# Causal attention: one head at a time with stacked halves, or two heads side by side in groups of four key tiles

## What was changed

Two heads are worked on at once, one in partitions 0 to 63 and one in 64 to 127. A step is one key tile of both heads: three products of 64 rows for each head (high by high, low by high, high by low) and one with ones that subtracts the maxima. The steps go in groups of four: first all products whose operands lie in 64 rows (scores, and the first pass for the maxima, with high parts only), then the four steps' products with the values, then the units that use the whole array (projections, values, transposed maxima, output). All but the value products share a ring of three pairs of PSUM banks. The totals are spread over 64 partitions by a product with ones, inverted on VectorE and multiplied into z ahead of the output product, which then takes both heads at once. GpSimd sets the probabilities of later keys on the diagonal to zero by a select, ahead of its adds. The values are projected pair by pair, and the copies of high parts and of a head's values by DMA are gone. The loops are unrolled.

```diff
-        PR = 4
-        LEAD = 2
-        PAIRS = [(qc, j) for qc in range(NC) for j in range(2 * qc + 2)]
+        NP = H // 2
+        PR = 6
+        RING = 3
+        PER = TC
+        STEP = [(hp, qc, kt) for hp in range(NP) for qc in range(NC) for kt in range((qc + 1) * TC)]
+        MAXIMA = [8, 6, 6, 8, 8] + [PER] * (GROUPS - 10) + [0] * 5
...
+            def room_for(unit):            # PE
+            n = AT[unit]
+            if n >= RING:
+                wait_freed(nc.tensor, UNIT[n - RING])
+            return unit_both[n % RING]
...
-                nc.tensor.matmul(bank_m[:, q0:C], k_both[p][:, kt], q_hi[p][:, at], start=True, stop=False)
-                last = nc.tensor.matmul(bank_m[:, q0:C], k_hi[p][0:MR, kt], q_lo[p][0:MR, at],
-                                        start=False, stop=not diagonal)
+                for n, (left, right) in enumerate(((k_hi[p], q_hi), (k_lo[p], q_hi), (k_hi[p], q_lo))):
+                    for m in range(2):
+                        nc.tensor.matmul(to[:, m, q0:C], left[HALF[m], keys], right[HALF[m], at],
+                                         start=n == 0, stop=False)
+                for m in range(2):
+                    last = nc.tensor.matmul(to[:, m, q0:C], ones_r[HALF[m], :], max_rows[HALF[m], at],
+                                            start=False, stop=True)
...
+                for m in range(2):
+                    last = nc.tensor.matmul(to[:, m, 0:n], q_hi[HALF[m], i * P:(i + 1) * P],
+                                            k_hi[hp % 2][HALF[m], c * C:c * C + n], start=True, stop=not diagonal)
...
+                for m in range(2):
+                    last = nc.tensor.matmul(out_bank[HALF[m], q0:C], v_pair[hp % 2][:, kt, HALF[m]],
+                                            prob[:, s % PR, m, q0:C], start=kt == 0, stop=kt == (qc + 1) * TC - 1)
...
-                for j in range(TC):
-                    last = nc.tensor.matmul(sum_bank[:, j:j + 1], acc[:, qc % 2, j * P:(j + 1) * P], sh.ones[:, 0:1],
-                                            start=True, stop=True)
+                for m in range(2):
+                    last = nc.tensor.matmul(side_bank[HALF[m], :], sh.ones[:, 0:W], acc[:, g % 2, m, :],
+                                            start=True, stop=True)
...
+            for k in range(GROUPS):
+                for unit in rows_phase(k):
+                    fill(unit)
+                if k - 1 in ENDS:
+                    total(ENDS.index(k - 1))
+                for s in range(k * PER, (k + 1) * PER):
+                    weigh(s)
+                for unit in whole_phase(k):
+                    fill(unit)
...
+                    # ACT, exponentials(s)
+                    act.wait_ge(weighted, s - PR + 1)
+                    act.wait_ge(summed, sums_of(s - PR))
+                nc.scalar.activation(prob[:, s % PR, :, q0:C], unit_both[n % RING][:, :, q0:C], ACT.Exp, scale=SCALE)\
...
+                # DVE
+                nc.vector.tensor_reduce(part_max[:, :, i, c], unit_both[n % RING][:, :, 0:cols], AX_X, ALU.max)\
+                    .then_inc(unit_freed[n % RING], 1)
...
+            def scale(g):
+                dve.wait_ge(totalled, g + 1)
+                nc.vector.reciprocal(inv[:, :], side_bank).then_inc(inv_done, 1)
+                dve.wait_ge(inv_done, g + 1)
+                dve.wait_ge(z_copied, g + 1)
+                nc.vector.tensor_tensor(z[:, g % 2, :], z[:, g % 2, :], inv[:, :], ALU.mult).then_inc(scaled, 1)
...
+            def hide_later(s):             # POOL
+                hp, qc, kt = STEP[s]
+                q0 = first_column(qc, kt)
+                block = prob[:, s % PR, :, q0:q0 + P]
+                pool.wait_ge(exp_done, s + 1)
+                nc.gpsimd.affine_select(out=block, in_=block, compare_op=ALU.is_ge, fill=0.0, base=0,
+                                        pattern=[[0, 2], [1, P]], channel_multiplier=-1).then_inc(hidden_later, 1)
...
+                if kt == qc * TC:
+                    for later in range(s, s + TC):
+                        hide_later(later)
...
+                    pool.wait_ge(summed, s)
+                    nc.gpsimd.tensor_tensor(sums, sums, prob[:, s % PR, :, q0:C], ALU.add).then_inc(summed, 1)
```

More of the change, by code:

```diff
@@ L1166, in _ @@
                 multiply(n)
[L1169 to L1188, removed]
 def load_heads_start(sp, a, sh):
     for m, name in enumerate(("b_K", "b_Q", "b_V")):
[L1194 to L1197, removed]
+        sp.dma_start(sh.bias_rows[:, m * P:(m + 1) * P],
+                     a["L1_attn_" + name].rearrange("(n two) d -> n (two d)", two=2)).then_inc(sh.bias_loaded, 16)
+    for m, name in enumerate(("W_K", "W_Q", "W_V")):
+        sp.dma_start(sh.w_heads[:, m, :, :], a["L1_attn_" + name].rearrange("h m d -> m h d"))\
+            .then_inc(sh.heads_loaded, 16)
 def attention1(nc, a, sh, out):
@@ L1237, in attention1 @@
[L1237 to L1279, removed]
@@ new lines, in attention1 @@
+        STEPS = len(STEP)
+        GROUPS = STEPS // PER
+        LAPS = GROUPS // NP
+        CHUNK_LAST = [s for s in range(STEPS) if STEP[s][2] == (STEP[s][1] + 1) * TC - 1]
+        ENDS = [s // PER for s in CHUNK_LAST]
+        TILES = [("maximum", hp, (i, b)) for hp in range(NP) for i in range(T) for b in range(i // TC + 1)]
+        MAXIMA = [8, 6, 6, 8, 8] + [PER] * (GROUPS - 10) + [0] * 5
+        STARTING = [[("turn", 0, 1), ("project", 0, 2), ("value", 0, 1)],
+                    [("value", 0, 2)],
+                    [("turn", 0, 2), ("project", 0, 3), ("mix", 0, 0)],
+                    [("value", 0, 3), ("project", 1, 0)]]
@@ new lines, in attention1, with rows_phase @@
+        WHOLE = [[("turn", 0, 2), ("value", 0, 3)],
+                 [("mix", -1, 3)],
+                 [("mix", 0, 0)],
+                 [("project", 1, 0)],
+                 [("turn", 0, 3), ("project", 1, 1)],
+                 [("mix", 0, 1), ("value", 1, 0)],
+                 [("turn", 1, 0), ("project", 1, 2)],
+                 [("mix", 0, 2), ("value", 1, 1)],
+                 [("turn", 1, 1), ("value", 1, 2)],
+                 [("project", 1, 3)]]
+        def rows_phase(k):
+            units = []
+            first = TC + sum(MAXIMA[:k])
+            for j in range(PER):
+                units.append(("scores", k * PER + j, None))
+                units += TILES[first + MAXIMA[k] * j // PER:first + MAXIMA[k] * (j + 1) // PER]
+            return units
@@ new lines, in whole_phase @@
+        def whole_phase(k):
+            if k < len(STARTING):
+                return STARTING[k]
+            return [(kind, k // LAPS + ahead, c) for kind, ahead, c in WHOLE[k % LAPS] if k // LAPS + ahead < NP]
+        BEFORE = [("project", 0, 0), ("project", 0, 1)] + TILES[0:TC] + [("value", 0, 0), ("turn", 0, 0)]
+        LAST = [("mix", NP - 1, NC - 1)]
+        UNIT = BEFORE + [u for k in range(GROUPS) for u in rows_phase(k) + whole_phase(k)] + LAST
+        AT = {u: n for n, u in enumerate(UNIT)}
@@ L1287, in attention1, with nth @@
+        FREED = {}
+        for r in range(RING):
+            for count, u in enumerate(u for u in UNIT[r::RING] if u[0] != "scores"):
+                FREED[u] = count + 1
+        def nth(kind, hp, c):
+            return hp * NC + c
+        wo = sb("wo", [P, NP, D])
+        bias = sb("bias", [P, 3, NP])
         row_o = sb("row_o", [P, D])
-        q_hi = [sb(f"q_hi{n}", [P, S], F32R) for n in range(2)]
-        k_both = [sb(f"k_both{n}", [P, S], F32R) for n in range(2)]
-        q_lo = [sb(f"q_lo{n}", [P, S], F32R) for n in range(2)]
+        q_hi = sb("q_hi", [P, S], F32R)
@@ L1291, in attention1 @@
+        q_lo = sb("q_lo", [P, S], F32R)
         k_hi = [sb(f"k_hi{n}", [P, S], F32R) for n in range(2)]
[L1292 to L1296, removed]
-        prob = sb("prob1", [P, PR, 2, C])
[L1298 to L1301, removed]
@@ L1302, in attention1 @@
-        own_tile = sb("own_tile", [TC, TC, P])
-        inv = sb("inv", [P, TC])
+        k_lo = [sb(f"k_lo{n}", [P, S], F32R) for n in range(2)]
+        max_rows = sb("max_rows", [P, S], F32R)
+        v_pair = [sb(f"v_pair{n}", [P, T, P]) for n in range(2)]
+        causal = sb("causal", [P, 2, P], BF16)
+        ident_b = sb("ident_b", [P, 2, P], BF16)
+        ones_r = sb("ones_r", [P, P], F32R)
+        prob = sb("prob1", [P, PR, 2, C])
+        acc = sb("acc", [P, 2, 2, C])
+        z = sb("z", [P, 2, C])
@@ L1371, in v_units, with first_column @@
[L1371 to L1379, removed]
+        unit_both = [sh.psum[:, 2 * r:2 * r + 2, :] for r in range(RING)]
+        out_bank = bank[2 * RING]
+        side_bank = bank[2 * RING + 1]
+        block = ctx.enter_context(nc.Block())
+        def first_column(qc, kt):
+            return max(0, kt * P - qc * C)
@@ L1418, in _ @@
-            for c in range(NC):
-                double_high(H - 1, (H - 1) % 2, c)
+            sp.dma_start(row_o[:, :], a["L1_attn_b_O"].partition_broadcast(P)).then_inc(row_loaded, 16)
```

(149 more changed lines are left out.)

487 lines of the change are left out of this document (139 added, 348 removed).

## The computation

```python
def _L1_attn_ref(x, W_Q, W_K, W_V, W_O, b_Q, b_K, b_V, b_O):      # x: (1, 2048, 128)
    q = jnp.einsum('bsm,hmd->bshd', x, W_Q) + b_Q                  # W_Q: (16, 128, 64)
    k = jnp.einsum('bsm,hmd->bshd', x, W_K) + b_K
    v = jnp.einsum('bsm,hmd->bshd', x, W_V) + b_V
    scores = jnp.einsum('bqhd,bkhd->bhqk', q, k) / jnp.sqrt(jnp.float32(D_HEAD))
    causal = jnp.tril(jnp.ones((seq, seq), dtype=bool))
    scores = jnp.where(causal, scores, jnp.float32(-jnp.inf))
    pattern = jax.nn.softmax(scores, axis=-1)
    z = jnp.einsum('bhqk,bkhd->bqhd', pattern, v)
    return jnp.einsum('bqhd,hdm->bqm', z, W_O) + b_O               # W_O: (16, 64, 128)

# the end of the reference
xn = _layernorm(x, axis=-1)
s = _L1_attn_ref(xn, ...)
g = _silu(_L1_ffn_ref(xn, ...))
return x + s * g
```

## Baseline

| | |
|---|---|
| median of three runs | 1723.64 us |
| profiled execution, its span | 1727.34 us, 1725.5 us |
| TensorE busy in the span | 1590.3 us (92%) |
| VectorE, ScalarE, GpSimd busy | 1095.6, 791.7, 677.9 us |
| chain that ended last | TensorE 53%, the largest line L1553 (values product) with 15% |
| TensorE line L1508 (maxima product) | 640 products, 265.6 us busy, 431 ns mean |
| adds into the output (L1752, DVE), first and last start | 731.7 us, 1721.0 us |

### One profiled run, no edit

One profiled execution on the slowest core, in us unless ns is written; L12 is line 12 of the kernel. 1 busy time (PEld: TensorE's weight loads), 2 busy tenths in 40 slices (PEclk: granted clock), 3 DMA queues, 4 the chain that ended last, 5 costly groups with the idle time before them and its releaser, 6 DMA issues.

```text
span 1725.5 us, 28813 instructions
## 1 busy us (share of the span) xinstructions
PE 1590.3 (92%) x9367; PEld 807.6 (47%) x9367; DVE 1095.6 (63%) x2298; ACT 791.7 (46%) x1224; POOL 677.9 (39%) x626
## 2 busy tenths in 40 slices
PE   4478899999999577999999999999999999999998
PEld 2458422222222243555555555555555555555554
DVE  5745688888888644555656655656566656556542
ACT  1024577777777524434434434434434433443433
POOL 1000000400000101275575575566566566566577
PEclk9588899999999889999999999999999999999999
DMA  4100011000000002101101101101100100100100
GB/s 162 61 0 1 32 55 64 21 2 1 1 2 1 15 1 52 51 1 39 38 13 25 38 14 24 38 14 24 38 20 18 38 24 14 38 26 12 37 1 25
DMA packets 32251, 46.64 MB, mean 27 GB/s; under 512 B 10544, under 2 KB 19760, under 8 KB 30640
## 3 DMA queue, kind: packets, MB, share of 16 engines
q1 hardware_dynamic: 32176, 45.64, 9.0%
HBM read 15.22 MB, written 5.24 MB: 12 GB/s over the span
## 4 chain that ended last, share of the span: by engine, by line
PE 53%; ACT 3%; DVE 3%; POOL 2%; issue 2%; ACTq 0%; DVEq 0%; POOLq 0%
PE psum L1553 15%; PE psum L1508 10%; PE psum L1535 8%; PE psum L1536 7%; PE psum L1573 3%; PE psum L1561 2%; PE psum L1498 2%; PE psum L1484 1%; DVE q_lo L1716 1%; ACT k_both L1652 1%; ACT prob L1671 1%; PE psum L1511 1%; PE psum L1540 1%; POOL acc L1462 1%; POOL acc L1465 1%
## 5 line engine op out<-in xcount | busy, mean ns | idle before, releaser
L1729 DVE TENSOR_REDUCE part_max<-psum 128x1 f32<-128x512 f32 (+3 forms) x640 | 384.7, 610 | 292.0 <-PE psum L1508 182.5
L1671 ACT ACTIVATE prob<-psum 128x1024 f32<-128x1024 f32 x320 | 300.7, 940 | 536.4 <-PE psum L1536 298.6
L1462 POOL TENSOR_TENSOR acc<-acc,prob 128x512 f32<-128x512 f32 (+1 forms) x256 | 292.2, 1141 | 176.8 <-ACT prob L1671 168.3
L409 DVE TENSOR_SCALAR w<-psum 128x512 f32<-128x512 f32 x512 | 328.0, 686 | 50.3 <-PE psum L321 36.1
L381 ACT ACTIVATE w<-psum 128x512 f32<-128x512 f32 x512 | 278.4, 596 | 102.6 <-PE psum L321 102.5
L1553 PE MATMUL psum<-prob,v_head 128*64 128x512 f32 (+3 forms) x1280 | 316.9, 556 | 0.5 <-ACT prob L1671 0.5
L1508 PE MATMUL psum<-k_both,q_hi 128*128 128x512 f32 (+3 forms) x640 | 265.6, 431 | 17.2 <-DVE part_max L1729 9.6
L1535 PE MATMUL psum<-q_hi,k_both 128*128 128x512 f32 (+3 forms) x640 | 281.4, 440 | 0.0
L338 PE MATMUL psum<-w,v_cols 128*32 128x512 f32 x2048 | 273.4, 607 | 0.0
L1465 POOL TENSOR_TENSOR acc<-acc,prob 128x512 f32<-128x512 f32 (+2 forms) x256 | 262.0, 1023 | 20.1
L1536 PE MATMUL psum<-q_lo,k_hi 68*128 68x512 f32 (+3 forms) x640 | 234.7, 367 | 0.0
(11 more groups left out here) (248 smaller groups left out, 1482.1 us busy)
## 6 DMA issues: line engine op xcount, KB each, us to landing
k_hi<-k_both SPq DMA_DIRECT2D x64, 128.0 KB, 2.2
q_hi<-q_hi SPq DMA_DIRECT2D x64, 128.0 KB, 2.2
v_head<-v_all SPq DMA_DIRECT2D x16, 512.0 KB, 3.0
parts_dram<-parts SPq DMA_DIRECT2D x4, 1024.0 KB, 4.7
q_rows<-parts_dram SPq DMA_DIRECT2D x32, 128.0 KB
k_rows<-parts_dram SPq DMA_DIRECT2D x32, 128.0 KB
x<-in_L_attn_x SPq DMA_DIRECT2D x4, 256.0 KB, 4.1
mask<-in_L_ffn_attention_mask SPq DMA_DIRECT2D x1, 1024.0 KB, 6.1
```

The source lines that it names most:

```text
L409: nc.vector.tensor_scalar(w[:, s % WR, 2 * m + 1, :], pair_bank[n % RING][1], 0.0, None, ALU.max)\
L1462: nc.gpsimd.tensor_tensor(sums[:, q0:C], sums[:, q0:C], pair[:, 0, q0:C], ALU.add)\
L1671: nc.scalar.activation(prob[:, n % PR, :, q0:C], st_slot[n % 2][:, :, q0:C], ACT.Exp, scale=SCALE)\
L1729: nc.vector.tensor_reduce(part_max[:, i, c:c + 1], src[:, 0:n], AX_X, ALU.max)\
```

## A guess before measuring

It took TensorE to bound the kernel from about 645 us on. Pairs falling from 126 to 110 us save 8 x 16 = 128 us, the start about 45: 1724 - 173, about 1550; predicted 1545 us, range 1465 to 1620.

## Measured

The edit saved 9.5% of the run time.

The changed kernel takes 1561.24 us (1559.11 to 1562.22, four runs) against 1724.59 us (1723.34 to 1729.88, four runs) of the kernel before on the same chips: a ratio of 0.9046, with a 95% interval of 0.9024 to 0.9067. That is 163 us less; the forecast was 1545 us.

The account below looks back on a forecast made before the run.

Parts of the forecast that it names:

- the 32-row products of the first attention: First attention: four run side by side, 497 ns each but 140.5 us busy for 1024; 64-row pairs should too; not overlapping 0.05.
- the scores as long as before: Score products of a head pair: four full products become four pairs of 64-row products, 32 us before and after.
- 64 us less for the maxima: Maxima product, run for two heads at once: 8 us less for each of eight pairs of heads.
- 80 us less for output, totals and masks: Half of the output products, one-column sums and causal masks: 10 us less for each of eight pairs.
- the change of tile shape: Entries into the value product's shape: 40 become 10 a pair, some 0.27 us each, 8 us less a pair.
- 12 us of stalls for a pair: Groups stall on VectorE's two-head maximum, three shared slots and GpSimd's adds and selects: 12 us added to 98 a pair.
- Narrower value products on the diagonal: Value products on diagonal tiles, made narrower: 2 us less TensorE work for a pair of heads.
- the forecast's 10 us a pair for side products and masks: Half of the output products, one-column sums and causal masks on TensorE: 10 us less for a pair of heads.
- The long start: Stretch where values and first maxima came before any score: to shrink by about 45 us.
- the forecast's 173 us: Whole kernel: total saving, 128 us from eight pairs of heads and about 45 us from the start.
- its own sum: Whole kernel: 1724 - 173, given as about 1550 us, while the stated prediction was 1545 us.

Follow-up runs that it names:

- a kernel with two other mends: Changed kernel with a value unit behind each projection and the reciprocal written back into PSUM: 1549.82 us (0.8981).

## Review

### Why the prediction was nearly right

The forecast was 1545 us with a range of 1465 to 1620, and 1561 us was measured. Its frame held: TensorE set the time before, and the change took work off it. Its busy time fell by 211 us, the span by 166. With both heads put into the same half of the array, nothing else changed, the kernel took 1806.9 us: pairs of 64-row products then start 0.46 us apart and not 0.23. This is what the whole change rests on, and the forecast took it from the 32-row products of the first attention.

The main cause of the gain is less work of the array because two heads use it at the same time, and it is spread over several terms. With the totals and the output products done as often as before the kernel took 52.2 us more, with the maxima run one head after the other 41.9 us more. The traces of the two kernels say the same. Here each product is given the distance from its start to the next one's, so that a wait counts with the product ahead of it, and the stretch runs from the first to the last value product (us):

| TensorE's product | before | changed |
|---|---|---|
| values product | 294.4 | 248.3 |
| scores | 308.7 | 310.3 |
| maxima | 173.7 | 111.0 |
| causal masks | 47.6 | 37.0 |
| totals | 57.4 | 28.2 |
| output | 65.0 | 32.3 |
| projection of queries and keys | 45.4 | 55.5 |
| projection of values | 0 | 30.7 |
| transposed maxima | 6.8 | 5.2 |
| whole stretch | 999.1 | 858.7 |

Of the 140 us by which the stretch is shorter, 63 lie in the maxima and 62 in totals and output. The forecast had the scores as long as before (308.7 and 310.3 us), 64 us less for the maxima (62.7), and 80 us less for output, totals and masks (72.5): these terms are right in size. Put back, the maxima gave 58 us more busy time, of which 17 us fell into waits.

The step that was mis-sized is the change of tile shape. The forecast took 0.27 us for each entry into the value product's shape, and 30 fewer for a pair of heads: 65 us in all. With 96 entries put back, the kernel took only 9.1 us more, 0.094 us each; for 240 that is 23 us, an estimate by proportion. The starts in the trace show the price as forecast, even 0.32 us a visit, but a group of four steps pays over half of it back: without a visit to the values in between, scores and maxima wait for the three slots that ScalarE and VectorE free. In the table the values product is 46 us shorter, while these waits stand in the rows of scores and maxima. So the forecast counted one effect in full and the other, as 12 us of stalls for a pair, by guess. No run measures these 12 us by themselves.

Two more terms were off. Narrower value products on the diagonal were to give 2 us a pair, 16 in all; only 32 of the 1280 records became narrower, by 128 of 512 columns, which at 0.22 us a record is some 1.8 us. And the projection of the values, which the forecast took off the start, was nowhere added to the pairs, where it takes 30.7 us. That the pairs came out near the forecast, at 107.3 us (858.7 / 8) instead of 110, is therefore partly luck: terms that were too large, one that was left out and a guess for the stalls made up for each other.

The select on GpSimd, part of the forecast's 10 us a pair for side products and masks, brought nothing: with the mask back on TensorE, for two heads at once, the kernel took 1561.12 us. TensorE's 10.5 us more work replaced as much waiting.

The long start shrank less than forecast: the first value product came 31.3 us earlier (714.9 to 683.6 us), not 45. From 645 us up to it, with TensorE busy for 24.9 of 38.6 us, the granted clock was 0.76, partly at 1.2 and partly at 2.4 GHz, where it was 0.95 before, with TensorE busy for 56.7 of 69.9 us. How many of the missing 14 us come from that, no run shows.

The forecast also had no term for the end. From the start of the last value product to the end it is 17.0 us instead of 11.5. These 5.5 us lie behind GpSimd's last add, in the longer row of steps there: the reciprocal alone takes 3.4 us where it took 0.2, and the output product, which stood beside the last adds before, now follows it. Ahead of that, in the last pair, where no maxima remain, GpSimd's adds of 2.4 us follow each other without a gap while TensorE waits. With half of GpSimd's adds left out the kernel took 1546.05 us, and 10 of these 15 us lay behind the last maximum; with VectorE taking half of the adds of the last chunk alone, a kernel with two other mends fell from 1549.8 to 1537.4 us, with 6.9 of these 12.5 us behind the last maximum.

Added up, the forecast's 173 us became 166 (the fall of the span): 14 us less at the start, 5.5 lost at the end, and 12 more in the pairs (140.4 for 128). Its stated 1545 us was some 5 us below its own sum.

The rest of TensorE's waiting stood with VectorE: a value unit put behind each projection, so that VectorE has time to empty the projection's slot, gave 12.3 us. Moving all such units ahead of the value products lost 24.5 us, for then the transposes waited for the reduces that the value products had covered.

### What to carry to other kernels

Where one engine is busy 98% of a stage, price a change by the distance of its starts in the timeline, and take off what the freed time will meet: the next engine's pace through shared slots. Grouping work by tile shape saves the changes of shape but bunches up the demands on the engines that empty the slots; the products that wait for nobody are best kept as cover for those that do. Work that is moved out of the start has to be charged where it lands. Look at the last lap by itself, because the look-ahead work that fed the bounding engine is missing there and another engine may set the end.

### What the hardware showed beyond that

VectorE's multiply of two SBUF operands of 128x512 took 1285 ns on average (691 at least, 2180 at most). The long ones began while one of GpSimd's adds was running (1.38 us at 766.87 us, the add running since 765.35); those that met no add, or that began 0.14 us ahead of one, took 0.69 us. With half of GpSimd's adds none of the 32 met an add, and the mean was 692 ns. With one operand in PSUM and all of the adds it was 688 ns, although most ran beside an add. The Trainium skill, page SBUF — State Buffer, section Who interferes with whom, says that a VectorE instruction with two SBUF inputs contends with a GpSimd instruction that reads SBUF, and that one with at most one SBUF input, apart from the modes that use both ports, does not; the three means agree. The 19 us that this took from VectorE were worth nothing in time, though: with the operand in PSUM the kernel took 1549.8 us, and 1549.0 us without.

A reciprocal of 128x512 takes 3.36 us, where a copy in its place took 0.69 us. Spreading the totals ahead of the inversion, so that one output product serves two heads, made an instruction of 4 columns into one of 512.

A busy share can hide waits: pairs that start 0.36 or 0.43 us apart instead of 0.23 are shown without any idle time, because the rows of the products before still run (0.40 and 0.50 us). The rows of the weight loads name the wait. Leaving the inversion out took 3.8 us off TensorE's busy time (1375.3), and half of the adds 5.7 us (1373.4), without taking any work from it.
